# A four-layer graph network: projections with the attention vectors folded into the weights, and another order of work in the first edge layer

**Trace summary.** How to read it: one execution, slowest core, us unless ns; L and a number is a source line. 1 busy time by engine, 2 the same in 40 slices (tenths; PEclk the granted TensorE clock), 3 DMA queues, 4 the chain that set the end, 5 groups by cost and what they waited for, 6 DMA issues and landing times. The chain is left out here.

```text
span 1769.9 us, 43046 instructions
## 1 busy us (share of the span) xinstructions
PE 1445.2 (82%) x12379; PEld 1313.9 (74%) x12379; DVE 1348.4 (76%) x2845; ACT 945.4 (53%) x1849; POOL 539.6 (30%) x571
## 2 busy tenths in 40 slices
PE   2898779999999855999999999869999799996000
PEld 1454579999999834898889889659999699995000
DVE  5998279999999795888888888465665577777165
ACT  0222568888888643776777777534444444443000
POOL 2000200000000112887888888530000000002384
PEclk9999989999999976999999999889999899998555
DMA  2200033323333002222222222000000000002222
GB/s 65 70 0 0 12 120 107 107 107 108 107 106 109 32 0 89 95 90 94 90 93 90 92 90 82 1 1 0 0 0 0 1 0 0 0 1 53 39 68 65
DMA packets 57605, 96.67 MB, mean 55 GB/s; under 512 B 19249, under 2 KB 31809, under 8 KB 57559
## 3 DMA queue, kind: packets, MB, share of 16 engines
q1 hardware_dynamic: 52157, 92.33, 15.1%
q0 software_dynamic: 4672, 3.55, 0.9%
q10 hardware_dynamic: 729, 0.25, 0.1%
HBM read 89.25 MB, written 6.82 MB: 54 GB/s over the span
## 5 line engine op out<-in xcount | busy, mean ns | idle before, releaser
L1145 PE MATMUL sums<-hs,kept 125*125 125x260 f32 x2500 | 386.5, 296 | 0.8 <-ACT kept L1171 0.8
L1656 POOL TENSOR_TENSOR second<-message,first 128x520 fp32r<-128x520 f32 x250 | 343.4, 1389 | 130.7 <-ACT first L1819 129.2
L1145 PEld LDWEIGHTS sums<-hs,kept 125*125 125x125 f32 x2500 | 322.5, 188 | 1.1 <-issue 1.1
L1171 ACT CAST kept<-dense 125x500 fp32r<-125x500 f32 (+1 forms) x350 | 186.4, 533 | 232.0 <-PE dense L1134 232.0
L1094 DVE TENSOR_TENSOR arena<-ids,node_pairs 128x1000 bf16<-128x1000 bf16 (+1 forms) x300 | 215.4, 761 | 92.3 <-PE dense L1134 87.5
L1439 PE MATMUL edge_rows<-hs,from_target 125*128 125x256 f32 x1250 | 280.1, 306 | 0.0
L1393 ACT ACTIVATE first<-edge_rows,scale 128x256 fp32r<-128x256 f32 x525 | 237.1, 478 | 28.1 <-PE edge_rows L1439 25.2
L1725 DVE TENSOR_TENSOR message<-edge_rows,scale 128x520 f32<-128x520 f32 (+1 forms) x325 | 215.6, 673 | 44.3 <-PE edge_rows L1921 40.7
L1346 DVE SCALAR_TENSOR_TENSOR second<-edge_rows,scale,first 128x256 fp32r<-128x256 f32 x525 | 235.2, 477 | 16.6 <-ACT first L1393 15.9
L1921 PE MATMUL edge_rows<-hs,from_target 125*128 125x260 f32 x1250 | 229.4, 305 | 1.2
L1819 ACT CAST first<-message 128x520 fp32r<-128x520 f32 x250 | 156.4, 627 | 116.2 <-DVE message L1725 113.8
(11 more groups left out here) (202 smaller groups left out, 2565.7 us busy)
## 6 DMA issues: line engine op xcount, KB each, us to landing
arena<-rows_dram SPq DMA_DIRECT2D x100, 406.2 KB
arena<-rows_dram SPq DMA_DIRECT2D x100, 375.0 KB
targets_dram<-hx SPq DMA_DIRECT2D x25, 127.0 KB
x_sb<-in_x SPq DMA_DIRECT2D x1, 3125.0 KB
out_dram<-x_sb SPq DMA_DIRECT2D x5, 625.0 KB
w_sb<-in_w SPq DMA_DIRECT2D x4, 256.0 KB
sources_dram<-hl SPq DMA_DIRECT2D x25, 2.0 KB
source_l<-sources_dram,ends_l POOLq DMA_INDIRECT x25, 2.8
```

Source lines behind the costliest of these rows:

```text
L1145: last = pe.matmul(sums[slot][:, 0:FX], kept[(slot + g) % 2][:, b, :], m["hs"][:, part, i + b, :], start=i + b == 0 and part == 0, stop=i ...
L1171: act.copy(kept[(slot + g) % 2][:, 0:n, :], dense[(slot + g) % 2][:, 0:n * P].rearrange("p (b n) -> p b n", n=P)).then_inc(block_kept, 1)
L1656: pool.tensor_tensor(second[:, p, 0:wide], message[:, p, 0:wide], first[:, p, 0:wide].bitcast(F32), ALU.subtract).then_inc(seconds, 1)
```

**Old kernel.**

| | before |
|---|---|
| time, median of 3 runs (lowest, highest) | 1776.18 us (1773.83, 1778.58) |
| the profiled execution: its own time | 1771.6 us |
| the profiled execution: span of the trace | 1769.9 us |
| TensorE busy | 1445.2 us (82%) |
| VectorE busy | 1348.4 us (76%) |
| ScalarE busy | 945.4 us (53%) |
| GpSimd busy | 539.6 us (30%) |
| projection 0 / 1 / 2 / 3, matmuls seen between | 183 and 222 / 607 and 643 / 1125 and 1166 / 1590 and 1632 us |
| first edge layer | about 222 to 605 us |

**Reference program.**

```python
def reference(x, src, dst, edge_weight, node_vec, W0, b0, W1, a_l, a_r, W2, b2, W3, attn_l, attn_r):
    # layer 0: weighted sum over edges
    h = x @ W0
    x = layernorm(x + relu(segment_sum(edge_weight[:, None] * h[dst], src) + b0))
    # layer 1: attention with 4 heads of 64
    h = (x @ W1).reshape(n, 4, 64)
    hl, hr = sum(a_l * h, -1), sum(a_r * h, -1)
    e = leaky_relu(hl[src] + hr[dst], 0.2)
    att = softmax of e over the edges of one src
    x = layernorm(x + segment_sum(att[:, :, None] * h[dst], src))
    # layer 2: hypergraph sums, there and back
    x = layernorm(x + D_inv * (H @ (B_inv * (H.T @ (x @ W2)))) + b2)
    # layer 3: one gathered row per node
    xt = (x @ W3).reshape(n, 4, 64)
    alpha_l, alpha_r = einsum('ehd,hd->eh', xt[src], attn_l), einsum('ehd,hd->eh', xt[dst], attn_r)
    alpha = softmax(leaky_relu(alpha_l + alpha_r, 0.01), over the heads)
    x = layernorm(x + broadcast(einsum('nh,nhd->nd', alpha[:n], xt[dst[:n]])))
    return x
```

**Modification.** In `project`, loops become straight code for 25 tiles; TensorE transposes x itself, without GpSimd's copy; the product is no longer copied to `hx` in layers 0 to 2, so that VectorE subtracts from PSUM; the weights of layers 1 and 3 get eight more columns, which hold the weights multiplied by the attention vectors and summed by head, so that `hl` and `hr` come out of the matmul. VectorE makes these columns during projection 0 (`fold_attention`). In `weighted_layer` the four buckets scaled whole are 4, 8, 16 and 20, all by ScalarE; the one-hot pieces are made at buckets 0, 4 and 8 of a half instead of 0, 1 and 3; two parts of the tile's finish move by one bucket. The general path, taken for other inputs, makes `hx` itself.

```diff
-    m["w"] = sb("w_sb", [128, 4, 2, F])
+    m["w"] = sb("w_sb", [128, 4, 2, F + 8])
...
-def project(nc, m, weight, layer, split, attn=None, d=None):
+def project(nc, m, weight, layer, split, attn=False, d=None):
...
+        wide = F + 8 if attn else F
...
             @block.sync
             def _(sync):
-                def store(j, slot, more):
-                    sync.wait_ge(step, steps * j + steps)
-                    sync.dma_start(d["targets"][bass.ds(P * j, P), :], m["hx"][:, at(j), :].rearrange(
-                        "p o e -> p (o e)")).then_inc(stored, 16)
+                for j in range(TILES):
+                    sync.wait_ge(read, j + 1)
+                    sync.dma_start(d["targets"][P * j:P * (j + 1), :], m["hx"][:, j, :]).then_inc(stored, 16)
                     with nc.allow_non_contiguous_dma(reason="2 KB"):
-                        sync.dma_start(d["sources"][bass.ds(P * j, P), :], m["hl"][:, at(j), :].rearrange(
-                            "p o h -> p (o h)")).then_inc(stored, 16)
-
-                in_pairs(sync, store)
+                        sync.dma_start(d["sources"][P * j:P * (j + 1), :], m["hl"][:, j, :]).then_inc(stored, 16)
                 sync.wait_ge(stored, 2 * 16 * TILES)
...
-            def tile(j, slot, more):
-                pool.wait_ge(turned, CREDIT + j - 1)
-                pool.tensor_copy(xs[slot][:, :], m["x"][:, at(j), :].rearrange("p o f -> p (o f)")
-                                 ).then_inc(staged, 1)
...
         @block.tensor
         def _(pe):
-            def turn(j, slot):
-                pe.wait_ge(staged, j + 1)
-                pe.wait_ge(turned_kept, CREDIT + j - 1)
+            def turn(j):
+                if j >= 2:
+                    pe.wait_ge(turned_kept, j - 1)
                 for c in range(2):
-                    last = pe.transpose(pt[slot][:, c * 128:c * 128 + P], xs[slot][:, c * 128:(c + 1) * 128],
+                    last = pe.transpose(pt[j % 2][:, c * 128:c * 128 + P], m["x"][:, j, c * 128:(c + 1) * 128],
                                         m["ident"][0:P, 0:P])
...
+            turn(0)
+            for j in range(TILES):
+                if j + 1 < TILES:
+                    turn(j + 1)
+                pe.wait_ge(turned_kept, j + 1)
+                if j >= 2:
+                    pe.wait_ge(read, j - 1)
                 for c in range(2):
-                    last = pe.matmul(ph[slot][:, 0:F], xt[slot][:, c, :], m["w"][:, weight, c, :],
+                    last = pe.matmul(ph[j % 2][:, 0:wide], xt[j % 2][:, c, :], m["w"][:, weight, c, 0:wide],
                                      start=c == 0, stop=c == 1)
...
-                if split:
-                    act.copy(row(hsv[:, 0], j), heads(ph[slot][:, 0:F])).then_inc(copied, 1)
-                act.copy(row(hxv, j), heads(ph[slot][:, 0:F])).then_inc(copied, 1)
+                act.copy(hsv[:, 0, j, :, 0:HD] if split else hxv[:, j, :, 0:HD], features(j)).then_inc(firsts, 1)
...
-                if attn is not None:
-                    for n, by in enumerate((by_l, by_r)):
-                        vec.tensor_tensor(heads(by[slot][:, :]), h, heads(m["attn"][:, attn + n, :]), ALU.mult
-                                          ).then_inc(step, s.one())
...
+            def fold_attention(k):
+
+                n, at_weight, by = times[k // 2]
+                if k % 2 == 0:
+                    vec.tensor_tensor(by[:, :, :], m["w"][:, at_weight, :, 0:F],
+                                      m["attn"][:, n:n + 1, :].to_broadcast([128, 2, F]), ALU.mult
+                                      ).then_inc(fold, 1)
+                else:
+                    vec.wait_ge(fold, k // 2 + 1)
+                    vec.tensor_reduce(m["w"][:, at_weight, :, F + 4 * (n % 2):F + 4 * (n % 2) + 4],
+                                      by[:, :, :].rearrange("p c (h d) -> p c h d", d=HD), AX.X, ALU.add)
+
+            for j in range(TILES):
+                vec.wait_ge(firsts, j + 1)
+                if attn and not d:
+                    vec.tensor_copy(m["hlr"][:, j, :], ph[j % 2][:, F:F + 8])
                 if split:
-                    vec.tensor_tensor(row(hsv[:, 1], j), h, row(hsv[:, 0], j).bitcast(F32), ALU.subtract
-                                      ).then_inc(step, s.one())
-                if attn is not None:
-                    vec.wait_ge(step, s.now())
-                    right = hxv[:, at(j), :, HD] if d else m["hr"][:, at(j), :]
-                    for by, into in ((by_l, m["hl"][:, at(j), :]), (by_r, right)):
-                        vec.tensor_reduce(into.rearrange("p o h -> p (o h)"), heads(by[slot][:, :]), AX.X, ALU.add
-                                          ).then_inc(step, s.one())
+                    last = vec.tensor_tensor(hsv[:, 1, j, :, 0:HD], features(j), hsv[:, 0, j, :, 0:HD].bitcast(F32),
+                                             ALU.subtract)
+                if d:
+                    vec.tensor_copy(m["hl"][:, j, :], ph[j % 2][:, F:F + 4])
+                    last = vec.tensor_copy(hxv[:, j, :, HD], ph[j % 2][:, F + 4:F + 8])
+                last.then_inc(read, 1)
+                if weight == 0 and j < 8:
+                    fold_attention(j)
...
-WHOLE0 = ((6, 18), (12, 23))
+WHOLE0 = ((4, 8, 16, 20), ())
...
-        fin_at = dict(zip([6, 8, 9, 11, 14], range(fin.parts - 1))) | {18: fin.parts - 1}
+        fin_at = dict(zip([6, 7, 9, 10, 14], range(fin.parts - 1))) | {18: fin.parts - 1}
...
-                    if nxt and b in (0, 1, 3):
-                        edges_onehot(*nxt, {0: 0, 1: 1, 3: 2}[b])
+                    if nxt and b in (0, 4, 8):
+                        edges_onehot(*nxt, b // 4)
```

**Effect.** Change in run time: -1.6%.

The changed kernel takes 1747.64 us (median of 4 runs, 1745.42 to 1748.32) against 1775.95 us for the kernel before in the same comparison: a ratio of 0.9838, 95% interval 0.9826 to 0.985, or 28.3 us less. The prediction was 1730 us, with a range of 1712 to 1750.

A forecast was written before the change was run, and what follows sets the result against it. TensorE was taken to bound the projections except at the tails where attention vectors are applied, with no engine slack in the first edge layer. 20.5 + 8 + 11 + 7 = 46.5 us off 1776.2 gave 1730 us, range 1712 to 1750.

The forecast's parts named there:

- The tail of projection 1: End of projection 1: folding leaves one narrow copy and one subtraction on VectorE, so 20.5 of the 21.5 us tail go.
- Starts and loops of the projections: Four projections: unrolling and reading straight from x cut TensorE's 4.2 us idle per projection, 11 us in all.
- The tail of projection 3: End of projection 3: a 17 us tail to the last store issue; two stores a tile stay, so only 8 us go.
- The first edge layer: First edge layer: two 0.48 us operations a tile move from VectorE to ScalarE, the next limit; 7 us saved in all.
- The new balance: First edge layer, per tile: VectorE falls from 14.1 to about 13.2, ScalarE rises from 12.8 to about 13.7; 0.3 us gained.
- the late load: First edge layer: later one-hot pieces delay row loads 2 us twice a tile, costing 100 us, ending near 1830; slower 0.03.

**Why the range held, and where the sum was wrong.**

The range of 1712 to 1750 us held the 1747.6 us, near its upper end. The sum promised 46.5 us and 28.3 came. Two of its four terms are in the result, two failed. That the time still fell into the range is partly luck: one stage went the other way, 17.5 us off its term, and the range reached 20 us above the sum.

**The tail of projection 1 (20.5 us): right in size, but not by the folding alone.** The step said that VectorE, with five 256-wide operations a tile, finishes 21.5 us after ScalarE's last copy, and that folding the attention vectors into eight weight columns leaves 1 us of it. The tail measured 0.5 us after the change. Not all of this is the folding: with layer 1 alone unfolded, and all else as changed, the stage took 53.8 us, against 39.7 folded and 63.8 before. So folding is worth 14.1 us of the stage's 24.1; straight code and the reads without copies give the rest, where the sum had given them 11 us over all four projections.

**Starts and loops of the projections (11 us): right in size.** The step gave GpSimd's copy of x, the memsets ahead of it and the loops 11 us. The stages of projections 0 and 2, which have no tail to lose, are 3.0 and 5.4 us shorter, and projection 1 lost 3.1 us beside its tail (24.1 less 21.0): 11.5 us in three of the four. What each of the three parts gives was not measured.

**The tail of projection 3 (8 us): wrong, 2.4 us came.** The step took about half of the 17 us tail for a gain, though the two stores of each tile remain. VectorE did finish at once, but SyncE still issued its last store 15 us after ScalarE's last copy, at the same 1.7 us a tile as before. The stores were the limit, not VectorE. Moving the 16-byte stores to GpSimd shortened the stage only from 53.1 to 48.5 us. The Trainium skill, in "Trainium Kernel Development and Optimization", Key Constraints, says that queues of different engines share the same DMA engines, so that a second issuer saves only issue time. The trace agrees: the DMA moved 74 GB/s at the end in both kernels, and the last ten row stores took 1.8 us each though they were alone on their queue. With each store of 125 rows cut into 120 and 5, the same bytes left in step with TensorE and the stage took 37.2 us.

**The first edge layer (7 us less): wrong, it took 10.5 us more, and this is the main cause of the missing gain.** The step named ScalarE as the next limit after two operations a tile moved to it from VectorE. What set the pace was the row load. A half's two row buffers are freed by the third one-hot piece, and the change moved that piece from bucket 3 to bucket 8. From there it takes about 10 us until the new rows are used: in one tile 5.15 us from the first piece to the end of the third and 10.18 us until the next first piece, 15.33 us in all. Over twenty tiles the mean rose from 14.92 to 15.19 us. VectorE waited 20.9 us for loads in 340 us, and not at all before. Three runs show it: with the pieces alone back at buckets 0, 1 and 3 the layer took 386.2 us and the kernel 1733.1; with the even order kept and the two loads of a half freed and waited for apart, so that the source rows are loaded again after the first piece, which alone reads them, 382.0 and 1730.2; with ScalarE's two operations alone given back, 400.3 and 1749.3, no gain at all. Not all of the 10.5 us is the load: with the old order and the new projections the layer was still 2.6 us longer than before, most of it in the first four tiles, where TensorE's granted clock stayed at 0.50 for longer; that the clock is the reason is not shown.

The new balance itself did what the sum gave it: without the late load a tile takes 14.63 or 14.65 us, against 14.92 before, which is about 7 us in 25 tiles. But the limit then was TensorE, busy for 339.6 of 340 us, and not ScalarE with 314.9. The prediction had named the late load as the strongest way to the other side, with the right mechanism and the wrong size: it put 100 us on 2 us twice a tile, and 20.9 us of waits came, about 1 us in one half of each tile. It did not read the load's duration from the trace, which was there to be read: the first one-hot piece of the layer starts 9 us after the first load (227.16 against 218.14 before the change). The old order left 12.2 us from the third piece to the next first one; five buckets of 14.9 / 25 = 0.6 us less leave 9.2 us for a load of 9 to 10 us, so a wait of up to 1 us was to be expected. The rate said the same: a tile loads 1.6 MB of rows, two loads of 406.2 KB and two of 375.0, and at the 108 GB/s of before these fill 14.8 of its 14.9 us.

**Why the load is that long.** With each load cut into 120 and 5 partitions the DMA share at the start of the layer rose from 0.26 to 0.72, the first rows were there 5.8 us after the first issue instead of 9.4, and the kernel took 1726.7 us in the even order, with no other edit. A transfer of 125 rows used less of the DMA than one of 120. The DMA packets of the traces show it too: in the changed kernel exactly five were in flight for 76 of the 100 us from 300 us on, and with the loads cut mostly ten to fifteen while rows moved. Each load of 125 closes with five packets of 4 bytes, each pair of 120 and 5 with twenty. The Trainium skill, "DMA: Bandwidth & Descriptors", section "Why a DMA increments its semaphore by 16 and not by 1", says that a transfer runs on the largest number of engines up to 16 that divides the slowest dimension of both sides. By that rule, as an estimate from the page, 125 rows run on 5 engines and 120 on 15. The traces agree, in the counts of packets and in the share of 0.30, which is near 5 of 16.

**What to carry to other kernels.**

When work is spread evenly over time, look at what the moved operation frees. Take the time from the last reader of a buffer to its next reader, set the measured duration of the load against it, and move the release or split it where the room is short. And where a queue of transfers sets the end, a faster producer gains nothing: first see whether the DMA share in that window is low while the queue is backed up, and whether the row count is the reason, as 125 was here.

**What the runs showed of the hardware that was not expected.**

- Transfers of 125 rows, loads and stores alike, held the DMA share near 0.3. Cutting 125 into 120 and 5 took 20.7 us from the first edge layer (400.5 to 379.8 us) in one kernel and 15.9 us from projection 3 (53.1 to 37.2 us) in another, though each added issues to SyncE's queue. About half of the 20.7 us lies ahead of the layer's fifth tile. The two were not run together, so what they give in one kernel is open.
